# Output weights waited for at the output projection and split inside tile 0, Q of tile 2 projected ahead of K's transposes of tile 1

### Which function is being tuned?

```python
qkv = jnp.einsum('bsd,ed->bse', hidden_states, Wqkv)
qkv = jnp.clip(qkv, -CLIP_QKV, CLIP_QKV)
q, k, v = jnp.split(qkv, [D_MODEL, 2 * D_MODEL], axis=-1)
q = _layer_norm(q, q_ln_w, q_ln_b)
k = _layer_norm(k, k_ln_w, k_ln_b)
...
scores = jnp.einsum('bqhd,bkhd->bhqk', q, k) * scale
scores = scores + slopes[None, :, None, None] * rel[None, None]
scores = jnp.where(causal[None, None], scores, jnp.float32(-1e+30))
probs = jax.nn.softmax(scores, axis=-1)
out = jnp.einsum('bhqk,bkhd->bqhd', probs, v).reshape(B, S, D_MODEL)
return jnp.einsum('bsd,ed->bse', out, Wout)
```

### What does the change do?

TensorE's wait for all weight units moves from ahead of `step(0)` into `project_out(0)`, which runs in `step(1)`. The lo parts of the four Wout units move from ahead of `step(0)` into it: on VectorE behind the second row maximum, on GpSimd behind `spread_q(1)`. In `step(0)` Q of tile 2 is projected ahead of the transposes of K of tile 1. SyncE's program is not touched.

```diff
@@ project_out(i), on TensorE
                 else:
                     pe.wait_ge(q_lo, 3)
+                if i == 0:
+                    for m in range(2):
+                        pe.wait_ge(w_lo[m], NU // 2)
                 for c in range(C):
@@ step(i), on TensorE
                 scores(i)
                 if i > 0:
                     turn_att(i - 1)
-                turn_k(i + 1)
+                if i > 0:
+                    turn_k(i + 1)
                 if two:
                     have_x(i + 2)
                     if i == 0:
...
                     pe.wait_ge(v_clipped, NT - 1)
                     project(NT - 1, 2, R[0][:, :])
+                if i == 0:
+                    turn_k(i + 1)
                 turn_q(i + 1)
@@ ahead of step(0), on TensorE
             pe.wait_ge(qk_clipped, 4)
             pe.wait_ge(v_clipped, 1)
-            for m in range(2):
-                pe.wait_ge(w_lo[m], NU // 2)
             for i in range(NT - 1):
@@ step(i), on VectorE
                 mask(i, 1)
                 row_max_of(i, 1)
+                if i == 0:
+                    weights_lo((12, 14))
@@ ahead of step(0), on VectorE
             first(1, chain0)
-            weights_lo((12, 14))
@@ step(i), on GpSimd
                 spread_k(i + 1)
                 spread_q(i + 1)
+                if i == 0:
+                    weights_lo((13, 15))
@@ ahead of step(0), on GpSimd
             split_x(2)
-            weights_lo((13, 15))
```

### Where does the old version spend its time?

One profiled execution on the slowest core, in us unless ns is written; L12 is line 12 of the kernel. 1 busy time (PEld: TensorE's weight loads), 2 busy tenths in 40 slices (PEclk: granted clock), 3 DMA queues, 4 the chain that ended last, 5 costly groups with the idle time before them and its releaser, 6 DMA issues. The chain is left out here.

```text
span 975.6 us, 14456 instructions
## 1 busy us (share of the span) xinstructions
PE 930.6 (95%) x5184; PEld 758.3 (78%) x5184; DVE 533.8 (55%) x918; ACT 430.5 (44%) x789; POOL 365.9 (38%) x358
## 2 busy tenths in 40 slices
PE   7499999998999999999999999999999799999994
PEld 5488887887788888888888888888887678888883
DVE  6788889785434443443443444344345656555546
ACT  6466667745442433434345245335324214333323
POOL 5577778851513403402412332232132302223312
PEclk9799999999999999999999999999999799999998
DMA  9311110301301101101201201111020041111002
GB/s 337 115 34 33 34 34 23 87 23 56 87 22 44 51 15 43 65 0 43 65 0 43 65 18 48 42 43 43 11 76 11 1 175 44 44 43 43 1 0 86
DMA packets 25546, 49.94 MB, mean 51 GB/s; under 512 B 3488, under 2 KB 3488, under 8 KB 25120
## 3 DMA queue, kind: packets, MB, share of 16 engines
q1 hardware_dynamic: 25504, 49.39, 16.1%
HBM read 43.09 MB, written 2.10 MB: 46 GB/s over the span
## 5 line engine op out<-in xcount | busy, mean ns | idle before, releaser
L1549 POOL TENSOR_TENSOR c_probs<-c_probs,c_mx 128x1024 f32<-128x1024 f32 x16 | 30.5, 1908 | 218.3 <-DVE c_mx L1465 218.3
L1426 DVE TENSOR_TENSOR q_lo<-cR,q_hi 128x512 fp32r<-128x512 f32 x60 | 41.5, 692 | 128.8 <-ACT q_hi L1333 128.8
L59 PE MATMUL cR<-wd_hi,c_ot_lo 128*128 128x512 f32 x256 | 102.2, 399 | 0.0
L59 PE MATMUL eF<-big_hi,x_cols_lo 128*128 128x512 f32 x256 | 99.9, 390 | 1.1 <-PEq L1072 1.1
L61 PE MATMUL cR<-wd_hi,c_ot_hi 128*128 128x512 f32 x256 | 100.7, 393 | 0.0
L60 PE MATMUL cR<-wd_lo,c_ot_hi 128*128 128x512 f32 x256 | 100.4, 392 | 0.0
L61 PE MATMUL eF<-big_hi,x_cols_hi 128*128 128x512 f32 x256 | 99.6, 389 | 0.0
L60 PE MATMUL eF<-big_lo,x_cols_hi 128*128 128x512 f32 x256 | 99.6, 389 | 0.0
L59 PE MATMUL cR<-x_cols_hi,big_lo 128*128 128x512 f32 x240 | 93.7, 391 | 1.5 <-DVE k_lo L1426 1.5
L1333 ACT ACTIVATE q_hi<-cR 128x512 fp32r<-128x512 f32 x60 | 35.9, 598 | 132.0 <-PE cR L61 132.0
L61 PE MATMUL cR<-x_cols_hi,big_hi 128*128 128x512 f32 x240 | 93.7, 391 | 0.0
(11 more groups left out here) (262 smaller groups left out, 2320.1 us busy)
## 6 DMA issues: line engine op xcount, KB each, us to landing
raw<-in_w_q SPq DMA_DIRECT2D x32, 256.0 KB, 2.7
raw<-in_w_d SPq DMA_DIRECT2D x32, 256.0 KB, 2.8
raw<-in_w_e SPq DMA_DIRECT2D x8, 1024.0 KB, 5.4
raw<-in_w_kv SPq DMA_DIRECT2D x16, 256.0 KB, 2.8
v_st<-v_st SPq DMA_DIRECT2D x32, 128.0 KB, 2.3
raw<-in_w_qkv SPq DMA_DIRECT2D x12, 256.0 KB, 4.7
x_tok<-in_x_rows SPq DMA_DIRECT2D x1, 2048.0 KB, 10.7
raw<-in_ctx_cols SPq DMA_DIRECT2D x8, 256.0 KB, 3.7
```

What stands on the lines that cost most here:

```text
L59: nc.tensor.matmul(out, ll, rh, start=start, stop=False)
L1426: return nc.vector.tensor_tensor(dst, src, hi.bitcast(F32), ALU.subtract).then_inc(done, 1)
L1549: nc.gpsimd.tensor_tensor(v2, v2, mx[:].unsqueeze(2).broadcast_to([P, 4 * TH, S]), ALU.subtract).then_inc(shifted, 1)
```

### What were the times without the change?

| what | us |
|---|---|
| median of three runs (lowest, highest) | 980.13 (978.21, 984.7) |
| the profiled execution: time, span | 977.36, 975.6 |
| TensorE busy, share of the span | 930.6, 95% |
| VectorE, ScalarE, GpSimd busy | 533.8, 430.5, 365.9 |
| TensorE's last matmul before tile 0 ends | about 23.5 |
| VectorE, tile 1's norm (2 instructions): start, duration | 33.45, 1.00 |
| VectorE, mask of half a tile (2 instructions); its row maximum | 1.29; 1.22 |
| the last of the four issues of a V swap, after the first; its landing, after its issue | 1.8; 2.3 |
| SyncE, issue of a 256 KB load of `raw`; of x | about 0.45; 0.38 |
| TensorE busy in 50 to 60 and in 70 to 150 | 10.0 of 10; 80.0 of 80 |
| mean granted clock in 28:29, 30:40, 42:43 (share of full) | 0.69, 0.50, 0.98 |

### Faster or slower?

The kernel now needs 1.1% more time.

The changed kernel took 989.93 us (median; 987.94 to 993.16), the kernel before, in six runs on the same chip, 978.18; the ratio is 1.0107, 95% interval 1.0076 to 1.0137. The profiled execution has a span of 986.2 us against 975.6, 10.6 more. VectorE and ScalarE were busy for almost the same time (535.4 and 430.4 us). TensorE was busy for 936.6 us, 6.0 more, with the same 5184 matmuls, since more of them ran at the lower clock; the other 4.6 us are idle time.

The account below looks back on a forecast made before the run. The prediction took TensorE to bound the kernel from about 50 us on. It added +5.8 (later first weighing) and +3 (half clock), +8.8 on 980.1, about 989, and forecast 988.5 us, range 981 to 993.

Parts of the forecast that it names:

- Tile 0's scores can start 7.5 us earlier: TensorE, tile 0: scores start once the lo part of Q is there, at 28.3 instead of 35.85, 7.5 earlier.
- GpSimd does the split last in its chain, so the swap is issued at 52.1: GpSimd and SyncE's queue: Wout's split ends at 51.0, so tile 0's V swap is issued about 52.1 instead of 44.79.
- VectorE's norm of tile 1: VectorE: the norm still ends at 34.45, so only some 4.5 us of the earlier scores can reach the softmax.
- The swap lands 2.3 us after its issue, perhaps a little more: Tile 0's V swap: its last issue lands after 2.3 us, at 56.2, perhaps a little more behind the two loads.
- The clock falls in the wait and costs 3 us: TensorE: idling some 11 us drops the clock; work behind the swap runs at half speed about 6 us, losing 3.
- +5.8 for the later weighing: TensorE, tile 0: the first weighing of V starts at about 56.3 instead of 50.50, 5.8 us later.
- VectorE's split inside the tile: VectorE, tile 0: its split of Wout takes 1.3 us and is hidden.
- the expected gain: Tile 0: if the swap is not held that long, the earlier scores carry through, gaining 4 to 5 us, time 975.5.

### Why was the prediction right in its mechanism and short in its size?

**The main cause.** Moving the splits of the output weights into tile 0 held up tile 0's V swap in SyncE's queue (the swap is the DMA that copies V between the two halves of the partitions, and the first weighing of V waits for it), because SyncE waits, in program order, to reload the slots of those weights before it reaches the swap. The swap was issued at 51.2 us instead of 44.8, and the first weighing of V started at 58.2 instead of 50.5, after 9.2 us in which TensorE waited for that DMA alone. With the swap issued ahead of those loads and nothing else altered, the kernel took 975.8 us against 989.9; its ratio to the kernel before (978.2) is 0.9979 (0.9947 to 1.0011). That is shown, not argued: GpSimd, whose split releases the queue, did its work at the same times in both.

The Trainium skill, page "DMA: Bandwidth & Descriptors", section "Anatomy of one DMA — SWDGE (gpsimd) path", says that DMA engines do not wait on semaphores: the wait happens on the issuing sequencer before dispatch. The traces agree: ahead of those waits the swap was issued at 38.8 us, behind them at 51.2.

**"Tile 0's scores can start 7.5 us earlier": right.** They started 6.7 earlier (29.14 for 35.85), as soon as the lo part of Q was there. That part itself ended 0.5 later than in the trace before, and the scores started 0.4 behind it.

**"GpSimd does the split last in its chain, so the swap is issued at 52.1": right in kind; it was issued at 51.2, 0.9 sooner than predicted, with two errors that cancel in part.** The prediction kept VectorE's norm of tile 1 at its old end. But that norm had held two instructions on 128x2 elements of 1.18 us each, beside GpSimd's split of the weights; with that split gone they took 0.17 and 0.16, so VectorE finished earlier and GpSimd's chain started 6.1 us earlier and not 4.5. Against that, the chain itself grew from 11.5 us to 12.4, since VectorE's split of Wout now ran beside it: GpSimd's second shift took 2.35 us for 1.91 and its split of K 1.71 for about 1.28, and VectorE's two subtractions took 3.72 for 1.29. These are the lines of the kernel before and, below, of the changed one (timeline):

```profile
29.35 2.48 POOL L925 TENSOR_TENSOR wout_lo<-raw,wout_hi 128x512 fp32r<-128x512 f32 x2
29.44 1.18 DVE L67 TENSOR_SCALAR rstd<-mv 128x2 int32<-128x2 int32 x1
30.66 1.18 DVE L74 TENSOR_TENSOR tmp<-rstd 128x2 f32<-128x2 f32 x1
```

```profile
29.97 0.17 DVE L67 TENSOR_SCALAR rstd<-mv 128x2 int32<-128x2 int32 x1
30.18 0.16 DVE L74 TENSOR_TENSOR tmp<-rstd 128x2 f32<-128x2 f32 x1
...
37.76 3.72 DVE L813 TENSOR_TENSOR wout_lo<-raw,wout_hi 128x512 fp32r<-128x512 f32 x2
38.58 2.35 POOL L910 TENSOR_TENSOR probs<-probs,mx 128x1024 f32<-128x1024 f32 x1
```

The Trainium skill, page "SBUF — State Buffer", section "SBUF: two separate sides", has VectorE with two SBUF inputs and GpSimd take one pair of ports in turn, each for a whole instruction. The traces agree for the subtractions from SBUF, which went from 1.29 to 3.72 us beside GpSimd's work.

**"The swap lands 2.3 us after its issue, perhaps a little more": the step that failed in size.** It took 5.0. In the old program the last four loads of 256 KB had been issued 8 to 9 us before the swap; now four of them stood in the 2.1 us ahead of it. With the swap held just as long but issued ahead of them, it landed in 2.3 us and the first weighing came 3.1 us earlier; the kernel took 987.0 us. The missing term is 2.7 us, and the prediction had put it at nothing but "a little more". Less the 0.9 by which the swap was issued sooner than predicted, it is about the 1.9 us by which the first weighing came later than predicted (7.7 us late, not 5.8). The Trainium skill, "DMA: Bandwidth & Descriptors", section "Queues, rings and completion order", says that on each DMA engine descriptors are consumed in ring order, which fits: the loads ahead of the swap went through the same queue.

**"The clock falls in the wait and costs 3 us": right, 3.5.** It fell to half in the wait and came back 7.6 us after the work had, where some 6 were predicted; the work from the first weighing to tile 1's scores took 11.53 us for 8.07. With 36 useless matmuls in the wait that work took 9.6 us and the kernel 986.1. The prediction had the wait begin at 45.5 and last 11 us; it began at 49.0 and lasted 9.2, as TensorE had also run at half clock from 41.9 to 48.7 after a short pause.

**The sum.** Predicted were +5.8 for the later weighing and +3 for the clock; the trace has +7.7 and +3.5, which makes the 11.1 us by which tile 1 starts later, and the span is longer by 10.6. The predicted 988.5 us came within 1.4 of the measured 989.9, and part of that is luck: the sum of +8.8 was laid on 980.1, the median of the three runs known then, and the kernel before took 978.2 in the six runs beside the change. On that base the same sum gives 987.0, and the measured step is 11.8 us. The forecast put within 1% ahead of slower by over 1%; the measured ratio is 1.0107, just beyond that border, which its interval (1.0076 to 1.0137) holds. The landing's 2.7 us are more than the 1.8 between the predicted sum of 8.8 and the 10.6 of the span.

**What had little or no part.** TensorE's new order had none: with K's transposes put back in front the kernel took 989.3 us, and the time gained ahead of the weighing turned into a wait of 14.7 us for the same DMA. VectorE's split inside the tile took three times what was predicted. Its own length was hidden behind the hold, as the prediction had it; its part in the loss is the 0.9 us by which it made GpSimd's chain longer. But when GpSimd's split alone was put back ahead of the tile, VectorE's became the one that held the queue (released at 44.0), and the kernel still took 984.1 us. In its trace the first weighing was only 0.6 us later than before the change, and 4.2 of the 4.6 us that the span was longer were the half clock behind a wait of 3.5 us.

**Where the expected gain went.** Removing 7.2 us of idle time ahead of the scores was worth, with the swap out of the hold, 2.4 us at the first weighing. There TensorE waited 2.8 us for tile 0's exponential, which stood behind ScalarE's work on K, the clock was at half from about 40.6 to 47.4, and the projection of K of tile 2 took 4.9 us instead of 2.9. Restoring the old order on top brought the first weighing forward by 3.3 us more and did not change the time (975.7 us): TensorE then waited 1.8 us for the lo parts of the probabilities, which VectorE did late, slowed beside GpSimd's split, and lost about as much again by half clock behind that wait.

### What carries over to other kernels?

When work that releases a buffer is moved later, look at every queue in which a wait for that buffer stands, and at what stands behind it: a transfer that does not need the buffer at all can be the one that pays. Price its landing by what is issued right ahead of it, not by its landing in a quiet queue. And a new wait on TensorE can cost more than its length, as the work behind it runs at half clock for a while: here that was 3.5 us more behind a wait of 9.2 us, and 4.2 more behind one of 3.5.

### What did the runs show of the hardware that was not expected?

The clock's fall and return didn't follow the length of the wait alone. Before the change it fell 4.9 us after TensorE had stopped and came back 6.2 us after it resumed. In the changed kernel it fell 3.1 us after TensorE had stopped and came back 7.6 us after it resumed. With GpSimd's split put back ahead of tile 0 it fell some 2.6 us after TensorE had stopped and came back only 9.3 us after it resumed with the small matmuls of the weighing. With 36 useless matmuls in the wait it stood at 1.00 until 60.5 and then fell while TensorE was busy with those small matmuls. The runs show this, not why.

Each of the V swap's four transfers of 128 KB within SBUF landed 2.3 us after its issue when no load had been issued in the 7 us before the swap. It took 3.5 us behind three loads of 256 KB issued in the 1.4 us before the swap (GpSimd's split put back ahead of tile 0), and 5.0 us behind four issued in the 2.1 us before it (the changed kernel).

Most of VectorE's instructions on 128x2 elements took 0.15 to 0.18 us, and up to 1.2 us while GpSimd subtracted 128x512 from SBUF; a chain of tiny instructions is not cheap to place beside such work.
